# One core, eight cross-attention batches and sixteen routed encoder layers: another order of SyncE's DMA issues

## Chip, core and metric

One Trainium2 chip, one NeuronCore of it. The metric is device time in microseconds of one execution of the whole program. Engines are named as in the profile: PE (TensorE matmul; PEld its weight loads), DVE (VectorE), ACT (ScalarE), POOL (GpSimd), SP (SyncE, which here only issues DMAs; SPq in the rows is its sequencer).

## What is computed

`x` is 8 batches of 512 rows of 256. Stage A adds a causal multi-query cross-attention over 64 context rows. Stage B is a mixture of four encoder layers of which each batch takes two; the reference runs all four and masks:

```python
x = x + xattn(layernorm(x), ctx, ctx, W_q, W_k, W_v, W_o)          # 16 heads of 64, causal mask
def encoder_layer(x, ...):                                          # per expert, 16 heads of 16
    q, k, v = split(x @ iw.T + ib, 3)
    attn = softmax(q @ k.T / sqrt(16))                              # 512 x 512 per head
    x = layernorm(x + (attn @ v) @ ow.T + ob, n1w, n1b)
    ff = relu(x @ l1w.T + l1b) @ l2w.T + l2b                        # 1024 wide
    return layernorm(x + ff, n2w, n2b)
gate_logits = x.mean(axis=1) @ gate_w.T + gate_b                    # top 2 of 4 experts
out = x + einsum('be,ebsd->bsd', softmax(gate_logits) * top2_mask, [encoder_layer_e(layernorm(x)) for e])
```

## The kernel before

Stage A (up to about 375 us) goes over the batches in tiles of 128 rows. Stage B goes over 16 **pairs** (batch, expert), `PAIRS`, and each pair over 32 **steps** `s` (`STEPS`). A step takes two heads: PE makes scores transposed (`scores`, L1194, into `b_st`), ACT exponentiates them (L1396, `prob_b`), PE multiplies by v every other step (`times_v`, L1209, into `b_o`). PE also makes the row maxima eleven steps ahead (`maxima`, L1172, into `b_max`; DVE reduces them, L1562). The maxima of a **group** of four heads (eight steps) are turned on PE (`turn_maxima`, L1181), copied by ACT (L1341, `shift`), and one DMA (`shift_rows`, L987) puts them as an extra row into the q half of the stacks, so that the score matmul subtracts them. `scores` of step 8g cannot start before the shift of group g has landed.

When a group's `b_o` is complete, ACT copies it to `o_raw` (L1350), and SP takes it apart: `gather_o` sends the outputs (L964, `o_flat`) and, through `turn_sums`, the softmax sums (L970, `z_turned`). After two groups (one half c of the heads) DVE inverts the sums (`invert_sums`, L1618, at step 20 for c = 0, at step 4 of the next pair for c = 1). `inverses_out` (L976) writes them to DRAM, `inverses_back` (L983) reads them back spread over the rows (`rz_b`), and DVE multiplies (`divide`, L1624, at step 28 or at step 8 of the next pair).

During the steps of pair i, PE also does the output projection (from step 10, L1222), the hidden layer (L1247) and the second layer (L1263) of pair i-1, and the q, k and v projections (L1146, L1156) of pair i+1. `fill_stacks(g)` (six DMAs of 128 KB, L958) fills group g of the stacks with q and k of the pair ahead. `load_x2T` (L928, 1 MB), `load_w_out` (L932, 512 KB) and `load_x2` (L948, 512 KB) fetch what the next pair's projections need; `load_x2T` stands in even pairs only.

The names end without digits in some rows: `x_b` is the tile `x2_b`.

## Time and profile before

| | |
|---|---|
| time, median of 3 runs | 1829.85 us (1821.75 to 1830.94) |
| profiled execution | 1827.56 us, span 1825.8 us from first to last instruction |
| mean granted TensorE clock | 0.963 of 2.4 GHz |
| PE busy | 1677.3 us, 92% of the span |
| DVE / ACT / POOL busy | 73% / 54% / 35% |
| pairs 1 to 14 together | 460.75 to 1681.76 us of the span |

The profiled execution is 2.3 us under the median. Times in rows count from the start of the span. A pair is cut here at its first score matmul.

### The profile page before, as it was taken

What the parts mean: (1) busy time and instruction counts of PE and PEld (TensorE: products, weight loads), DVE (VectorE), ACT (ScalarE), POOL (GpSimd) and SP (SyncE); (2) the same over time, 40 slices, a digit from 0 to 9 for tenths busy, and PEclk for the clock granted to TensorE, in tenths of its full rate; (3) what the DMA queues carried; (4) which work ended last, traced back from release to release, by engine and by line L of the source; (5) the groups of instructions that cost most, each with busy time, mean ns of one, the idle gap of its engine ahead of it and who ended that gap; (6) DMA issues with size and microseconds to landing.
All of it is one profiled execution on the core that took longest, in us unless ns stands there. A gap on an engine that the chain in (4) does not pass through costs nothing.

```text
span 1825.8 us, 29249 instructions
## 1 busy us (share of the span) xinstructions
PE 1677.3 (92%) x10064; PEld 1007.6 (55%) x10064; DVE 1336.0 (73%) x2270; ACT 986.7 (54%) x1548; POOL 637.9 (35%) x596
## 2 busy tenths in 40 slices
PE   7999998887899999999999899999999998999977
PEld 2666665542464656465655555555656464645446
DVE  4899998765768676767777777777686877686724
ACT  3444444344565656556565566665656565656542
POOL 1455544610233333323243333333333233333234
PEclk9999999977999999999999999999999999999887
DMA  2455555755657575656566655657565667573431
GB/s 88 173 191 203 180 188 210 187 136 118 143 134 168 135 184 122 161 140 179 126 164 139 155 133 156 164 127 176 147 167 137 140 155 172 122 169 81 161 103 37
DMA packets 152871, 272.72 MB, mean 149 GB/s; under 512 B 24356, under 2 KB 63908, under 8 KB 150436
## 3 DMA queue, kind: packets, MB, share of 16 engines
q1 hardware_dynamic: 152740, 271.04, 57.1%
q8 instruction: 75, 1.23, 0.3%
q14 instruction: 56, 0.46, 0.1%
HBM read 164.54 MB, written 46.66 MB: 116 GB/s over the span
## 4 chain that ended last, share of the span: by engine, by line
PE 55%; DVE 16%; DMA 13%; issue 6%; ACT 5%; SPq 2%; POOL 2%; ACTq 0%; DVEq 0%; POOLq 0%
PE b_shared L1263 10%; DMA z_turned<-o_raw 8%; PE b_shared L1247 7%; PE b_st L1194 7%; PE b_o L1209 7%; DVE neg_max L1562 6%; PE a_bank L301 5%; PE b_max L1172 5%; PE a_scores L275 4%; DMA stack<-shift 2%; ACT prob_b L1396 2%; PE b_shared L1222 2%; DMA z_scratch<-rz_turned 1%; PE b_shared L1156 1%; PE b_shared L1146 1%
## 5 line engine op out<-in xcount | busy, mean ns | idle before, releaser
L1562 DVE TENSOR_REDUCE neg_max<-b_max 128x2 f32<-128x1024 f32 x507 | 620.3, 1223 | 288.7 <-PE b_max L1172 283.8
L1396 ACT ACTIVATE prob_b<-b_st 128x1024 f32<-128x1024 f32 x512 | 526.2, 1028 | 475.7 <-PE b_st L1194 474.5
L1446 POOL TENSOR_TENSOR rstd_b<-var_eps_b,minus_half 128x1 f32<-128x1 f32 x128 | 91.3, 713 | 564.2 <-DVE var_eps_b L1568 564.2
L1194 PE MATMUL b_st<-stack 49*128 49x512 f32 x1024 | 261.2, 506 | 23.8 <-DMA stack<-shift 13.8
L1209 PE MATMUL b_o<-prob_b,v_aug 128*32 128x512 f32 x2048 | 281.2, 622 | 0.1
L1172 PE MATMUL b_max<-stack 48*128 48x512 f32 x1014 | 232.5, 454 | 39.6 <-DVE neg_max L1562 36.7
L1194 PEld LDWEIGHTS b_st<-stack 49*128 49x128 f32 x1024 | 98.4, 187 | 240.8 <-ACT prob_b L1396 109.1
L1439 POOL TENSOR_TENSOR hid_parts<-hid_full,hid_parts 128x512 fp32r<-128x512 f32 x128 | 169.1, 1322 | 153.0 <-ACT hid_full L1380 153.0
L1263 PE MATMUL b_shared<-w,hid_parts 128*128 128x256 f32 x1536 | 202.3, 286 | 5.7 <-DVE act_parts L1593 4.8
L1263 PEld LDWEIGHTS b_shared<-w,hid_parts 128*128 128x128 f32 x1536 | 188.7, 191 | 23.0 <-issue 21.7
L1172 PEld LDWEIGHTS b_max<-stack 48*128 48x128 f32 x1014 | 99.0, 191 | 99.4 <-DVE neg_max L1562 82.0
L1427 POOL TENSOR_TENSOR qk_parts<-qk,qk_parts 128x512 fp32r<-128x512 f32 x64 | 86.9, 1359 | 177.8 <-ACT qk_parts L1335 177.8
L275 PE MATMUL a_scores<-G,xnT 128*128 (+1 forms) x256 | 117.1, 601 | 4.5 <-ACT VW L438 3.5
L301 PE MATMUL a_bank<-VW,attnT 128*128 128x256 f32 x512 | 119.9, 387 | 1.2 <-ACT attnT L392 0.3
L1373 ACT ACTIVATE hid_parts<-b_shared,b_hid 128x256 fp32r<-128x256 f32 x256 | 108.5, 483 | 20.8 <-PE b_shared L1247 20.8
L1247 PE MATMUL b_shared<-act_parts,w_a 128*128 128x256 f32 x768 | 112.7, 301 | 0.0
L1380 ACT ACTIVATE hid_full<-b_shared,b_hid 128x256 f32<-128x256 f32 x256 | 109.6, 495 | 0.0
L1247 PEld LDWEIGHTS b_shared<-act_parts,w_a 128*128 128x128 f32 x768 | 104.0, 205 | 7.3 <-DVE r L1582 3.7
L1146 PE MATMUL b_shared<-x2T_b,w_a 128*128 128x512 f32 x384 | 107.8, 418 | 0.0
L1247 PE MATMUL b_shared<-act_parts,w_b 128*128 128x256 f32 x768 | 105.3, 287 | 1.0 <-ACT hid_full L1380 0.5
L301 PEld LDWEIGHTS a_bank<-VW,attnT 128*128 128x128 f32 x512 | 95.5, 192 | 18.8 <-ACT attnT L392 4.1
L1222 PE MATMUL b_shared<-w_out,act_parts 128*128 128x256 f32 x384 | 72.4, 323 | 34.5 <-DVE r L1582 21.5
(126 smaller groups left out, 2085.2 us busy)
## 6 DMA issues: line engine op xcount, KB each, us to landing
stack<-qk_parts SPq DMA_DIRECT2D x384, 128.0 KB, 5.7
w_a<-w_scratch SPq DMA_DIRECT2D x32, 1024.0 KB, 5.7
w<-w_scratch SPq DMA_DIRECT2D x64, 512.0 KB, 5.5
w_scratch<-w_parts SPq DMA_DIRECT2D x48, 512.0 KB, 3.7
w_b<-w_scratch SPq DMA_DIRECT2D x16, 1024.0 KB, 6.8
w_full<-in_w_all SPq DMA_DIRECT2D x48, 256.0 KB, 3.9
rows<-in_rows SPq DMA_DIRECT2D x16, 768.0 KB, 5.3
x2T_scratch<-x2T_parts_a SPq DMA_DIRECT2D x8, 1024.0 KB, 4.4
```

The source lines that it names most:

```text
L275: last = pe.matmul(score_banks[t % 2][:, half * 512:(half + 1) * 512], xnT[:, t % 2, c, :], G[:, c, half * 8:half * 8 + 8, bass.ds(b, 1), ...
L301: last = pe.matmul(out_bank[:, 0:D], attnT[:, m, :], VW[:, m, :], start=(m == 0), stop=(m == M - 1))
L1146: last = pe.matmul(bank[:], w_a[:, a, c, u * P:(u + 1) * P], x2T[:, b, c, :], start=(c == 0 and (a, b) == (0, 0)), stop=(c == C - 1 and (a ...
L1172: last = pe.matmul(max_banks_of(n, m)[:, k, :], q_stack[stack_rows(h, 0), h // 2, qc * P:(qc + 1) * P], k_stack[stack_rows(h, 0), h // 2, ...
L1194: last = pe.matmul(st_banks[:, k, :], k_stack[stack_rows(h, 1), h // 2, kc * P:(kc + 1) * P], q_stack[stack_rows(h, 1), h // 2, :], start= ...
L1209: last = pe.matmul(o_bank[32 * j:32 * j + 32, :], v_aug[:, odd, kc, first:first + VW], prob[:, (s - 1 + j // 2) % RING, j % 2, :], start=( ...
L1247: last = pe.matmul(bank[:, m % 2 * D:(m % 2 + 1) * D], w_1[:, a, c, m % 4 * P:(m % 4 + 1) * P], act_parts[:, b, c, half * D:(half + 1) * D ...
L1263: last = pe.matmul(bank[:, 0:D], hid_parts[:, a, m, t * P:(t + 1) * P], w_2[:, b, m, :], start=(m == 0 and (a, b) == (0, 0)), stop=(m == M ...
L1380: last = act.activation(hid_full[:, n % 2, k * D:(k + 1) * D], bank[:, k * D:(k + 1) * D], ACT.Relu, bias=b_hid[:, m:m + 1])
L1396: act.activation(prob[:, s % RING, :, :].rearrange("p n q -> p (n q)"), st_banks[:].rearrange("p n q -> p (n q)"), ACT.Exp).then_inc(prob_ ...
L1439: pool.tensor_tensor(hid_parts[:, 1, 2 * q:2 * q + 2, half * D:(half + 1) * D], hid_full[:, n % 2, :].rearrange("p (m n) -> p m n", m=2), ...
L1562: dve.tensor_reduce(neg_max[:, g, qc, half:HG:2], max_banks_of(n, m)[:], X, ALU.max, negate=True).then_inc(max_done, 1)
```

## The change

It touches SP's program alone. No instruction is added or removed; the other engines' programs are the same.

- In the start-up of stage B, the fills of groups 2 and 3 of the first pair move from ahead of stage A's last stores to behind the first shift.
- Early in a pair, the shift of group 1 moves ahead of `inverses_back` of the pair before.
- In the middle of a pair, the gather of group 1, `inverses_out` of half 0, the shift of group 3 and `inverses_back` of half 0 move ahead of the loads of x turned, w_out and x2. The shift of group 3 comes between the two inverse DMAs, in pair 0 too.

```diff
                 load_qk(second)
+
+            def first_shift():
+                shift_rows(0, 0)
                 for g in (2, 3):
                     fill_stacks(g)
-
-            def first_shift():
-                shift_rows(0, 0)
                 taken(-1, V + 3)
                 load_v(expert_of(1, True))
...
                     inverses_out(i - 1, 1)
+                shift_rows(i, 1)
+                if before:
                     inverses_back(i - 1, 1)
-                shift_rows(i, 1)
...
                     load_sums(i - 1)
+                gather_o(i, 1)
+                inverses_out(i, 0)
+                shift_rows(i, 3)
+                inverses_back(i, 0)
                 if left > 2 and even:
                     load_x2T(i + 2)
                 if before:
                     taken(i, PROJ + 3)
                 load_w_out(e_here)
                 load_x2(i)
-                gather_o(i, 1)
-                if before == 0:
-                    shift_rows(i, 3)
-                inverses_out(i, 0)
-                inverses_back(i, 0)
-                if before:
-                    shift_rows(i, 3)
```

SP's program at the end of stage A, before: the first two rows are the end of the fills of group 3, then come stage A's last stores, and the last row is the shift of group 0 of pair 0.

```order
L958 DMA stack<-qk_parts 16x2x1024
L958 DMA stack<-qk_parts 16x4x512 x2
L183 DMA x_scratch<-x 128x256 [waits a_x2_ready]
L197 DMA w_scratch<-w_parts 128x1024 [waits a_piece_low] x2
L177 DMA out<-x 128x256 [waits a_x1_ready]
L183 DMA x_scratch<-x 128x256 [waits a_x2_ready]
L177 DMA out<-x 128x256 [waits a_x1_ready]
L183 DMA x_scratch<-x 128x256 [waits a_x2_ready]
L987 DMA stack<-shift 2x2x512 [waits b_shift_sb]
```

After, from the load that stood ahead of the twelve fills to the first of them:

```order
L920 DMA b_qk<-in_b_qk 128x4
L183 DMA x_scratch<-x 128x256 [waits a_x2_ready]
L197 DMA w_scratch<-w_parts 128x1024 [waits a_piece_low] x2
L177 DMA out<-x 128x256 [waits a_x1_ready]
L183 DMA x_scratch<-x 128x256 [waits a_x2_ready]
L177 DMA out<-x 128x256 [waits a_x1_ready]
L183 DMA x_scratch<-x 128x256 [waits a_x2_ready]
L987 DMA stack<-shift 2x2x512 [waits b_shift_sb]
L958 DMA stack<-qk_parts 16x2x1024
```

The stores follow the loads at once, and the 1.5 MB of fills stand behind the shift.

SP's program in the middle of pair 0, before. The first row is the end of the fills of group 1, the last row the beginning of those of group 2; what a row waits for stands in brackets.

```order
L958 DMA stack<-qk_parts 16x4x512 x2
L928 DMA x2T_b<-x2T_scratch 128x2048
L932 ISA
L932 DMA w_out<-w_scratch 128x1024
L948 DMA x_b<-x_scratch 128x4x256
L964 DMA o_flat<-o_raw 64x512 [waits b_o_sb]
L970 DMA z_turned<-o_raw 32x1x64
L987 DMA stack<-shift 2x2x512 [waits b_shift_sb]
L976 DMA z_scratch<-rz_turned 64x64 [waits b_z_inverted]
L983 DMA rz_b<-z_scratch 128x1x512 [waits b_rz_moved]
L958 DMA stack<-qk_parts 16x2x1024 [waits b_st_mm]
```

The same place after the change:

```order
L958 DMA stack<-qk_parts 16x4x512 x2
L964 DMA o_flat<-o_raw 64x512 [waits b_o_sb]
L970 DMA z_turned<-o_raw 32x1x64
L976 DMA z_scratch<-rz_turned 64x64 [waits b_z_inverted]
L987 DMA stack<-shift 2x2x512 [waits b_shift_sb]
L983 DMA rz_b<-z_scratch 128x1x512 [waits b_rz_moved]
L928 DMA x2T_b<-x2T_scratch 128x2048
L932 ISA
L932 DMA w_out<-w_scratch 128x1024
L948 DMA x_b<-x_scratch 128x4x256
L958 DMA stack<-qk_parts 16x2x1024 [waits b_st_mm]
```

The sums (L970) now stand right behind the fills of group 1, and 2 MB of loads stand behind the inverses. The shift (L987) has passed behind the wait for the inverses here; in all later pairs it stood behind both inverse DMAs and now stands between them.

SP's program early in a pair, before (here of pair 1; z_scratch holds the inverses in DRAM):

```order
L970 DMA z_turned<-o_raw 32x1x64
L944 ISA
L944 DMA w<-w_scratch 128x2x512
L976 DMA z_scratch<-rz_turned 64x64 [waits b_z_inverted]
L983 DMA rz_b<-z_scratch 128x1x512 [waits b_rz_moved,b_o_ready]
L987 DMA stack<-shift 2x2x512 [waits b_shift_sb]
```

And after:

```order
L970 DMA z_turned<-o_raw 32x1x64
L944 ISA
L944 DMA w<-w_scratch 128x2x512
L976 DMA z_scratch<-rz_turned 64x64 [waits b_z_inverted]
L987 DMA stack<-shift 2x2x512 [waits b_shift_sb]
L983 DMA rz_b<-z_scratch 128x1x512 [waits b_rz_moved,b_o_ready]
```

The shift no longer stands behind the wait for the inverses' write to DRAM (`b_rz_moved`); the read back now stands behind the wait for ACT's copy of the maxima (`b_shift_sb`).

## Rows read from the trace of the kernel before

**Rows 1.** Page: busy us (share of the span) and instructions of each engine.

```profile
PE 1677.3 (92%) x10064; PEld 1007.6 (55%) x10064; DVE 1336.0 (73%) x2270; ACT 986.7 (54%) x1548; POOL 637.9 (35%) x596
```

**Rows 2.** List of waits: engine, line, released by: us in total, times, longest.

```profile
PE b_st L1194 <- DMA stack<-shift: 13.8, 13, 4.5
```

**Rows 3.** Pairs 7 and 12, all 14 summed: us, busy, PEclk, DMA share, GB/s.

```profile
985.86:1075.78 89.92, 83.99 (x549) 50.05 (x546) 65.39 (x107) 52.20 (x80) 29.39 (x27) 0.96 0.61 146
1422.63:1508.02 85.39, 81.50 (x548) 48.87 (x545) 65.45 (x107) 52.08 (x80) 29.46 (x27) 1.00 0.64 154
sum 1221.01, PE 1154.63 PEld 694.10 DVE 907.56 ACT 729.61 POOL 409.68; mean PE 82.47 PEld 49.58 DVE 64.83 ACT 52.11 POOL 29.26
```

**Rows 4.** Timeline, start of stage B: start, us, what, [idle before <- releaser].

```profile
357.51 9.37 SPq L958 DMA_DIRECT2D stack<-qk_parts  x12
371.27 0.66 SPq L987 DMA_DIRECT2D stack<-shift  x1
376.18 1.21 DVE L577 TENSOR_REDUCE colsum<-x2T_a 128x2 f32<-128x1024 f32 x1
379.52 0.80 PE L1194 MATMUL b_st<-stack 49*128 49x512 f32 x2 [4.53 <-DMA stack<-shift]
380.79 1.23 DVE L1562 TENSOR_REDUCE neg_max<-b_max 128x2 f32<-128x1024 f32 x1 [3.40 <-PE b_max L1172]
```

**Rows 5.** Timeline, middle of pair 0.

```profile
422.13 0.58 ACT L1350 COPY o_raw<-b_o 128x512 f32<-128x512 f32 x1
434.75 0.55 DVE L1618 RECIPROCAL rz_turned<-z_turned 64x64 f32<-64x64 f32 x1 [8.27 <-DMA z_turned<-o_raw]
436.43 0.80 PE L1172 MATMUL b_max<-stack 48*128 48x512 f32 x2 [7.34 <-DVE neg_max L1562]
```

**Rows 6.** Timeline, early in pair 7.

```profile
999.35 0.50 SPq L976 DMA_DIRECT2D z_scratch<-rz_turned  x1
999.77 0.57 ACT L1341 CAST shift<-b_turn 4x512 fp32r<-4x512 f32 x1 [0.22 <-PE b_turn L1181]
1002.02 0.67 SPq L983 DMA_DIRECT2D rz_b<-z_scratch  x1
1002.74 0.59 SPq L987 DMA_DIRECT2D stack<-shift  x1
1005.95 0.50 PE L1194 MATMUL b_st<-stack 49*128 49x512 f32 x2 [1.63 <-DMA stack<-shift]
1007.97 0.68 DVE L1624 TENSOR_TENSOR o_flat<-o_flat,rz_b 128x512 f32<-128x512 f32 x1
```

**Rows 7.** Chain that ended last, near its end: start, us, what.

```profile
1773.73 3.98 DMA rz_b<-z_scratch
```

**Rows 8.** By line, fills of group 1 in pair 0: ns min/median/max, first, last start.

```profile
L958 SPq DMA_DIRECT2D stack<-qk_parts x6: 596/621/739, 419.2 to 422.7; - x6
...
DMA to landing us min/median/max: 4.5/5.3/5.8
```

**Rows 9.** Pair 0, steps 18 to 21 and 22 to 29: columns as in rows 3.

```profile
420.67:428.59 7.92, 6.19 (x41) 2.09 (x38) 4.02 (x4) 4.58 (x5) 0.00 (x0) 1.00 1.05 192
436.43:456.83 20.40, 17.43 (x64) 4.97 (x65) 10.40 (x9) 7.65 (x8) 0.00 (x0) 0.50 0.35 60
```

**Rows 10.** Timeline, pair 8 and first steps of pair 9.

```profile
1118.17 0.71 SPq L928 DMA_DIRECT2D x2T_b<-x2T_scratch  x1
1133.62 0.66 SPq L983 DMA_DIRECT2D rz_b<-z_scratch  x1
1163.74 1.66 PE L1146 MATMUL b_shared<-x2T_b,w_a 128*128 128x512 f32 x6
```

**Rows 11.** Page, DMA issues: count, KB each, median us to landing.

```profile
x2T_b<-x2T_scratch SPq DMA_DIRECT2D x8, 1024.0 KB, 8.9
```

**Rows 12.** Step 16 of pairs 11 and 12: columns as in rows 3.

```profile
1373.22:1378.88 5.66, 4.60 (x25) 4.02 (x24) 4.22 (x9) 1.51 (x2) 2.11 (x3) 0.70 0.84 231
1459.82:1463.97 4.15, 3.09 (x24) 2.51 (x24) 3.28 (x8) 1.51 (x2) 1.45 (x3) 1.00 0.68 196
```

## The prediction, made blind

> **What bounds the kernel now.** I read the page first: PE is busy 92% of the span, DVE follows well behind [rows 1]. So a gain must come out of PE's gaps or of PE's clock. The list of waits names few gaps with a DMA behind them: PE's score matmuls wait 13.8 us in all, 13 times, for the shift's DMA, 4.5 us the longest [rows 2]. Then I cut the stretch of pairs 1 to 14 at each pair's first score matmul: together 1221.0 us, but pair 12 takes 85.4 and pair 7 takes 89.9, with the same work [rows 3]. The pairs that wait little for a shift and keep the clock (2, 6, 10, 12, 14) come to 85.5 once their small waits are taken off; I take that as the floor, 14 of them as 1197, so 24 us stand above it. The reader is to see in [rows 3] that pair 7's granted clock is 0.96 and pair 12's 1.00: a wait costs its own length and sometimes a spell at 1.2 GHz after it. Last I read the two places of the start-up where PE stands longest: 4.53 us for the first shift [rows 4] and 7.34 us in the middle of pair 0 [rows 5].
>
> **Early in a pair (pairs 1 to 15).** In pair 7 ACT has the shift ready at 999.77 + 0.57 = 1000.34, and SP has sent the inverses out by 999.85. But SP then waits for their landing, issues the read back at 1002.02 and the shift only at 1002.74; PE, free from about 1004.32, starts at 1005.95, 3.21 us after the issue and after a gap of 1.63 [rows 6]. With the shift ahead of the read back it goes out at about 1000.4, and even with the same 3.21 us it lands at 1003.6, before PE wants it. So the gap closes wholly, and what is next on PE is its own work. The gaps of this kind are 13.8 less the first shift's 4.53, 9.3 us [rows 2, 4]: term A, 9.3. Pairs 4 and 7 also lost the clock behind it: pair 7 is 89.92 - 85.5 - 1.63 = 2.8 over the floor, pair 4 nearly the same: term B, 5.6. Bounds for A and B together: 8 (the shift still late in half of the pairs) and 15.
>
> What this moves back: the read back of the inverses now waits for ACT's shift. In pair 7 it does not get later (the shift is out by 1001.1, the inverses land at 1002.0). It takes 3.98 us where the chain shows it [rows 7], so it lands at 1006.0; DVE's division stands at 1007.97 without an idle time [rows 6], and would stand at 1006.3. That is 0.3 us to spare where the gap was largest, more elsewhere. I cost it at nothing; the rivals take up its cover.
>
> **Middle of pair 0.** The fills of group 1 go out until 422.7 + 0.6 and the last lands 5.8 us after its start, 428.5 [rows 8]. Before, 2 MB of loads and the gather queued behind them, and DVE got the sums at 434.75 after 8.27 us of idling, from 426.48; PE's next maxima waited 7.34 us for DVE [rows 5]. ACT's copy is ready at 422.71 [rows 5], so now the gather goes out right behind the fills, and its 136 KB land about 0.7 us after them (a fill of 128 KB takes a sixth of the fills' pace, some 0.9): 429.2. DVE still idles 2.7 us, 5.5 less, and so PE's gap shrinks to 1.8: term C, 5.5. Bounds 4 and 7.3. Behind the old gap PE ran at 1.2 GHz for eight steps in 20.40 us, 2.55 a step, against four steps in 7.92, 1.98 a step, at 2.4 GHz: 4.6 us [rows 9]. Gaps of 1.2 and 1.6 us cost pairs 4 and 7 the clock, so 1.8 us probably does so again; I count none of the 4.6.
>
> In later pairs the same move lets the sums land sooner, but PE shows no wait there that DVE's idling causes; no gain. The 2 MB now go out behind the read back. In pair 8 x turned left at 1118.17 and would leave after 1133.62, some 16 us later; its first reader starts at 1163.74 [rows 10], 28 us behind that, against 8.9 from issue to landing [rows 11]. w_out and x are read later still, beside the projections from step 10. The shift of group 3 passes one DMA wait and gains; in pair 0 it newly stands behind the inverses, goes out near 430.5 and has until step 24, two steps later. Cost nothing; without that cover the price is the overlap itself, some microseconds in every second pair.
>
> **Start of stage B.** The first shift goes out at 371.27 in either order, since ACT makes it then. Before, it lay behind 1.5 MB of fills, issued from 357.51 for 9.37 us, and the stores, and landed 8.2 us later [rows 4]. Now the stores go out some 9 us earlier, and the queue is nearly empty: with 3.2 us as in [rows 6] it lands at 374.5, before PE comes free at 374.99. PE starts 4.53 us earlier, but DVE is at its column sums until 377.39 and can take the next maxima 3.4 us earlier than before [rows 4]: term D, 3.4. Bounds 2 and 7 (the spell at 1.2 GHz here ending sooner). The fills take 9.4 us from 371.9; the first six are out by 376.6 and landed by 382.4. Their first reader is step 5, not before 375 + 5 x 1.98 = 385; the loads behind them have until step 8.
>
> **The clock in step 16.** With no wait to blame on the shift, step 16 takes 5.66 us in pair 11 and 4.15 in pair 12, granted clock 0.70 and 1.00 [rows 12]; PE's gap there is the same. Six pairs (1, 3, 5, 8, 11, 13) read like pair 11, all six among the nine that waited over 0.35 us for their shift; none of the other five does. With the waits gone I keep two of the six: term E, 4 x 1.5 = 6. Bounds: all 14 fall (12 lost), none falls (9 gained).
>
> **Sum.** 9.3 + 5.6 + 5.5 + 3.4 + 6.0 = 29.8 us. The profiled execution took 1827.56, so 1797.8; the median of the runs shown is 2.3 us over it, so **1800 us**.
>
> **Rivals.**
> - *The clock goes on falling.* Step 16 falls in twelve to fourteen pairs: E turns from +6 to -9 or -12, and the time is 1815 to 1818. For it: the gap that it follows stays. Against it: the five quiet pairs. Chance 0.15.
> - *Pair 0 keeps the clock.* If a gap of 1.8 us does not bring the clock down, C gains 4.6 more: 1795. For it: pair 7's is the only gap of that size in [rows 6] and comes with others near it. Against it: pair 7 did fall, behind 1.63 us. Chance 0.15. The Trainium skill ("TensorE: Matmul & The Clock Gate", section "Why this matters for your kernels") names long idle gaps between bursts of matmuls as what drops the clock; by that rule the old 7.34 us did it, the new 1.8 would not, and this rival's time comes out; pair 7 in [rows 3, 6] disagrees.
> - *The shift stays late.* It still stands behind the wait for z_inverted; were the sums inverted 2 us later than in [rows 6], A, B and E would be lost and C and D remain: 1821. Nothing that the change moves lies ahead of that gather. Chance 0.05.
> - *Slower: the division becomes the wait.* If the read back took over a microsecond more than 3.98, DVE would stop in front of its maxima in step 8 of every pair. If each such wait cost what pair 7's did, 14 pairs of 89.9 would make 1259 against 1221: +38 less C and D, 1859. It decides from 0.3 us in pair 7; the read back stays behind the same few DMAs as before, and that speaks against it. Chance 0.05.
> - *Late loads.* If x turned landed after its reader in the seven odd pairs from pair 3 on, at 5 us each, 35 us would eat all gains: 1835. The 28 us of [rows 10] against 8.9 [rows 11] speak against it. Chance 0.03. The Trainium skill ("DMA: Bandwidth & Descriptors", section "Rules for kernel authors") says to issue a load early and wait for it late; three loads are issued later here, so by that rule this is the rival to fear; the rows leave it 19 us.
>
> **Chances and range.** The forecast itself (1790 to 1812, with its terms between their bounds) has 0.57. The range is 1787 to 1816: the low end is 1800 less 4.6, 3 from E and about 5 from D and the start's clock; the high end lets step 16 fall in most pairs or closes half of A and B. Faster by over 0.5% means under 1820.7, slower over 1839.0, and 0.5% is about what a measurement of this kernel can tell from no change: the forecast, the first two rivals and some of the third are faster, 0.90; same 0.05; slower 0.05.
>
> **What the changed profile would show.** A: the wait of b_st for stack<-shift under 1 us in all, and pairs near 85.5. B: no clock under 0.99 in pairs but for step 16. C: DVE's idle time before the first L1618 near 2.7 us, PE's gap near 1.8. D: the first L1194 near 375. The division in step 8 without idle time. I am wrong if that division waits, if the qk projections of odd pairs wait for x turned, or if pairs stay near 87 with falls in step 16 or somewhere new.

## The result, and the profile after

The changed kernel takes 1799.92 us (median of 4 runs, 1798.04 to 1803.0) against 1826.41 us for the kernel before on the same chip: a ratio of 0.9859, 95% interval 0.984 to 0.9878. Run once more beside its variants it came to 1802.48 us and 0.9888 (0.9866 to 0.991). So the change brings 20 to 26 us. The profiled execution's span went from 1825.8 to 1796.3 us.

In the changed kernel the lines behind about L1094 are two lower: the score matmul L1194 is L1192, the maxima L1172 are L1170, DVE's reduction L1562 is L1560, the inverses L1618 are L1616, the division L1624 is L1622.

The page's row of busy times: PE does the same instructions in 13.6 us less [rows 1]; that part of the gain is the clock's.

```profile
PE 1663.7 (93%) x10064; PEld 1000.6 (56%) x10064; DVE 1337.1 (74%) x2270; ACT 987.2 (55%) x1548; POOL 639.5 (36%) x596
```

In the list of waits of the kernel before PE's scores had 13.8 us behind the shift [rows 2]. In that of the changed kernel no such line is left. What PE still waits for is DVE's reduction of the maxima; first the line of the kernel before, then that of the changed one (in us: total, times, longest):

```profile
PE b_max L1172 <- DVE neg_max L1562: 36.7, 68, 7.3
```
```profile
PE b_max L1170 <- DVE neg_max L1560: 32.3, 70, 1.9
```

The stretches of the changed kernel, cut at the first score matmul: pair 0, pairs 1 to 14, pair 15 with the tail, then pairs 5, 7 and 12. After the stretch and its length stand the busy times of PE, PEld, DVE, ACT and POOL, the granted clock, the DMA share and GB/s.

```profile
375.57:448.52 72.95, 61.84 (x316) 24.41 (x316) 48.58 (x62) 38.76 (x45) 7.50 (x5) 0.86 0.67 138
448.52:1652.90 1204.38, 1146.50 (x7621) 688.49 (x7618) 908.84 (x1477) 729.77 (x1120) 411.39 (x377) 1.00 0.63 150
1652.90:1796.30 143.40, 110.17 (x705) 73.24 (x702) 72.21 (x160) 64.61 (x112) 48.47 (x47) 0.86 0.34 105
792.35:880.64 88.29, 83.01 (x547) 50.12 (x545) 64.37 (x107) 52.19 (x80) 29.31 (x27) 0.98 0.63 149
966.03:1052.08 86.05, 81.81 (x548) 48.96 (x545) 65.23 (x107) 52.20 (x80) 29.45 (x27) 1.00 0.66 153
1394.43:1479.82 85.39, 81.51 (x549) 48.87 (x546) 65.32 (x107) 52.08 (x80) 29.45 (x27) 1.00 0.64 154
```

Pair 7 fell from 89.92 to 86.05 us, pair 12 stayed at 85.39 [rows 3]. All even pairs of 2 to 14 now stand at 85.4; 14 such pairs would be 1195.5. The 29.5 us of the two spans come from four places: the first score matmul stands 3.95 us earlier, pair 0 is 8.28 shorter, pairs 1 to 14 are 16.6 shorter, pair 15 and the tail 0.7.

The timeline early in pair 7 of the changed kernel (start, us, what):

```profile
979.45 0.50 SPq L976 DMA_DIRECT2D z_scratch<-rz_turned  x1
979.94 0.57 ACT L1339 CAST shift<-b_turn 4x512 fp32r<-4x512 f32 x1 [0.23 <-PE b_turn L1179]
980.54 0.61 SPq L987 DMA_DIRECT2D stack<-shift  x1
981.66 0.64 SPq L983 DMA_DIRECT2D rz_b<-z_scratch  x1
984.42 0.50 PE L1192 MATMUL b_st<-stack 49*128 49x512 f32 x2
986.46 0.68 DVE L1622 TENSOR_TENSOR o_flat<-o_flat,rz_b 128x512 f32<-128x512 f32 x1
```

SP issues the shift 0.03 us after ACT's copy ends, before 2.40 us after it [rows 6]. Its semaphore stands at 982.39, 1.85 us after the issue, and PE's scores start without an idle time. The read back comes behind it and the division stands without an idle time too.

The start of stage B and the middle of pair 0, for comparison with [rows 4] and [rows 5]:

```profile
372.59 0.69 SPq L987 DMA_DIRECT2D stack<-shift  x1
375.57 0.49 PE L1192 MATMUL b_st<-stack 49*128 49x512 f32 x2 [0.61 <-DVE neg_max L1560]
...
425.36 0.55 DVE L1616 RECIPROCAL rz_turned<-z_turned 64x64 f32<-64x64 f32 x1 [2.40 <-DMA z_turned<-o_raw]
427.03 0.79 PE L1170 MATMUL b_max<-stack 48*128 48x512 f32 x2 [0.47 <-DVE neg_max L1560]
```

The first scores come 2.98 us after the shift's issue in place of 8.25, and DVE, no longer the DMA, releases them. In the middle of pair 0 DVE idles 2.40 us in place of 8.27 and PE 0.47 in place of 7.34; in a second profile of the changed kernel it is 3.54 and 2.61.

### The profile page after: what moved, and what is told of

The parts are those of the page before. It is cut to its first block, busy times and chain, and to the rows that moved or that the text cites. A ratio compares the mean times of both kernels' runs of the same rounds, so it can differ in the third digit from the quotient of the medians.

```text
span 1796.3 us, 29249 instructions
## 1 busy us (share of the span) xinstructions
PE 1663.7 (93%) x10064; PEld 1000.6 (56%) x10064; DVE 1337.1 (74%) x2270; ACT 987.2 (55%) x1548; POOL 639.5 (36%) x596
## 4 chain that ended last, share of the span: by engine, by line
PE 67%; DVE 17%; issue 6%; DMA 5%; ACT 3%; SPq 1%; POOL 1%; DVEq 0%; POOLq 0%; ACTq 0%
PE b_shared L1261 10%; PE b_o L1207 9%; PE b_shared L1245 9%; PE b_st L1192 9%; PE b_max L1170 7%; DVE neg_max L1560 7%; PE a_bank L301 5%; PE a_scores L275 4%; DMA z_turned<-o_raw 3%; PE b_shared L1144 3%; PE b_shared L1220 2%; PE b_shared L1154 2%; PE b_turn L1179 1%; DVE act_parts L1591 1%; DVE r L1567 1%
## 5 line engine op out<-in xcount | busy, mean ns | idle before, releaser
L1560 DVE TENSOR_REDUCE neg_max<-b_max 128x2 f32<-128x1024 f32 x507 | 620.5, 1224 | 284.2 <-PE b_max L1170 279.8
L1192 PE MATMUL b_st<-stack 49*128 49x512 f32 x1024 | 258.8, 501 | 11.1 <-ACT prob_b L1394 10.1
L1170 PE MATMUL b_max<-stack 48*128 48x512 f32 x1014 | 231.6, 452 | 35.3 <-DVE neg_max L1560 32.3
L1192 PEld LDWEIGHTS b_st<-stack 49*128 49x128 f32 x1024 | 97.8, 185 | 224.1 <-ACT prob_b L1394 108.6
L1170 PEld LDWEIGHTS b_max<-stack 48*128 48x128 f32 x1014 | 97.5, 188 | 98.2 <-DVE neg_max L1560 80.6
L1425 POOL TENSOR_TENSOR qk_parts<-qk,qk_parts 128x512 fp32r<-128x512 f32 x64 | 88.3, 1381 | 166.0 <-ACT qk_parts L1333 166.0
```

The costliest lines, as they stand in the source:

```text
L1170: last = pe.matmul(max_banks_of(n, m)[:, k, :], q_stack[stack_rows(h, 0), h // 2, qc * P:(qc + 1) * P], k_stack[stack_rows(h, 0), h // 2, ...
L1192: last = pe.matmul(st_banks[:, k, :], k_stack[stack_rows(h, 1), h // 2, kc * P:(kc + 1) * P], q_stack[stack_rows(h, 1), h // 2, :], start= ...
L1560: dve.tensor_reduce(neg_max[:, g, qc, half:HG:2], max_banks_of(n, m)[:], X, ALU.max, negate=True).then_inc(max_done, 1)
```

## The experiments

Eleven runs. All kernels were profiled, and most timed beside the kernel before on the same chip; each ratio is to the kernel before on that chip, and the chips are not the same in all rows. "Above 1195.5" is what pairs 1 to 14 took beyond 14 quiet pairs; "waits" is what PE waited in these pairs in steps 6, 8 and 10 in idle times of 0.3 us or more; "falls" is the number of these pairs whose granted clock fell in step 16.

| kernel | first scores | pair 0 | pairs 1 to 14 | above 1195.5 | waits | falls | ratio of times (95%) |
|---|---|---|---|---|---|---|---|
| before | 379.5 | 81.2 | 1221.0 | 25.5 | 11.3 | 6 | 1 |
| before, second profile | 380.9 | 81.3 | 1218.7 | 23.2 | 14.7 | 4 | 1 |
| start of stage B alone | 379.7 | 79.6 | 1218.1 | 22.6 | 14.6 | 3 | 0.9983 (0.9964 to 1.0002) |
| middle block alone | 382.3 | 73.4 | 1214.7 | 19.2 | 13.0 | 4 | 0.9958 (0.994 to 0.9976) |
| early block alone | 380.5 | 81.4 | 1207.9 | 12.4 | 4.7 | 4 | 0.9911 (0.9887 to 0.9935) |
| changed | 375.6 | 73.0 | 1204.4 | 8.9 | 4.0 | 3 | 0.9859 (0.984 to 0.9878) |
| changed, second profile | 378.6 | 73.1 | 1206.8 | 11.3 | 5.6 | 4 | 0.9888 (0.9866 to 0.991) |
| loads later still | 378.9 | 75.2 | 1205.1 | 9.6 | 4.6 | 2 | 0.989 (0.9868 to 0.9912) |
| sums alone ahead | 377.2 | 75.3 | 1218.1 | 22.6 | 17.0 | 5 | 0.99 (0.9873 to 0.9927) |
| all loads behind | 373.8 | 78.1 | 1287.1 | 91.6 | other | other | 1.0333 (1.0296 to 1.0369) |
| rows alone between | 377.5 | 75.4 | 1195.3 | -0.2 | 1.1 | 0 | 0.986 (0.9836 to 0.9883) |
| the same, second time | 377.9 | 77.4 | 1195.8 | 0.3 | 0 | 1 | 0.9825 (0.9798 to 0.9852) |
| the same, read back first | 377.6 | 78.5 | 1202.4 | 6.9 | 3.2 | 2 | 0.9868 (0.984 to 0.9896) |

### The three edits apart

**Early block alone.** The kernel before with one line moved:

```diff
                     inverses_out(i - 1, 1)
+                shift_rows(i, 1)
+                if before:
                     inverses_back(i - 1, 1)
-                shift_rows(i, 1)
```

> Of the three edits only the one early in a pair: the shift of group 1 goes out ahead of the read back of the inverses. The theory (terms A, B and E belong to this edit alone): pairs 1 to 14 come to about 1204 us, as in the changed kernel, with PE's waits for the shift gone but for the first; pair 0 stays near 81 us and its first score matmul near 379.5; so 16 to 20 us faster than before, a time of 1807 to 1811. Rival: a part of what pairs 1 to 14 gained came from the block in the middle of a pair, which lets the sums of half 0 land sooner; then this kernel keeps five or more falls of the clock in step 16 and gains only 8 to 12 us, 1815 to 1819.

Measured: 1813.32 us (1811.48 to 1814.62), 13 us by the medians and 16 by the ratio. The stretches are pair 0 and pairs 1 to 14:

```profile
380.45:461.85 81.40, 65.87 (x318) 26.32 (x318) 46.49 (x60) 38.27 (x44) 5.13 (x4) 0.77 0.43 101
461.85:1669.75 1207.90, 1149.13 (x7622) 690.35 (x7618) 908.12 (x1477) 729.19 (x1120) 410.50 (x377) 0.99 0.63 150
```

Of PE's waits for the shift only the first remains:

```profile
PE b_st L1195 <- DMA stack<-shift: 5.3, 1, 5.3
```

The time lies between the two ranges; the places decide for the theory: pair 0 and the start are those of before, and pairs 1 to 14 gained 11 to 13 us, where the whole change brings 12 to 17. They stand 1 to 3.5 us above the changed kernel's two profiles. DVE still idles up to 3 us for the sums of half 0 here, so a microsecond or two may be the middle block's; the spread of the profiles does not let me tell.

**Middle block alone.** The kernel before with the block ahead of the loads:

```diff
+                gather_o(i, 1)
+                inverses_out(i, 0)
+                shift_rows(i, 3)
+                inverses_back(i, 0)
                 if left > 2 and even:
                     load_x2T(i + 2)
...
                 load_x2(i)
-                gather_o(i, 1)
...
```

> Of the three edits only the block in the middle of a pair: sums, inverses and shift of group 3 ahead of x turned, w_out and x. The theory: this edit shortens pair 0 alone, by 5.5 (without the clock) to 10 us (with it), and leaves the waits for the early shift at about 9 us and pairs 1 to 14 at 1219 to 1222; a time of 1817 to 1822. Rival one: DVE's shorter idling for the sums in the middle of later pairs also pays, and pairs 1 to 14 come to 1216 or less; a time near 1812. Rival two: pair 0's gain in the changed kernel hung on the start of stage B, and alone this edit brings under 3 us; a time over 1823.

Measured: 1819.8 us (1815.46 to 1825.82), 7 to 8 us faster. Pair 0, pairs 1 to 14, and PE's wait for the shift:

```profile
382.29:455.68 73.39, 61.98 (x317) 25.06 (x318) 46.55 (x60) 38.18 (x44) 5.13 (x4) 0.85 0.48 111
455.68:1670.39 1214.71, 1146.99 (x7620) 689.01 (x7617) 908.47 (x1477) 729.17 (x1120) 409.02 (x377) 0.99 0.63 149
```
```profile
PE b_st L1191 <- DMA stack<-shift: 13.9, 12, 5.3
```

Pair 0 gives 7.8 us, and the waits for the early shift stay at 13.9 less 5.3, 8.6 us: the theory. Pairs 1 to 14 came out 4 to 6 us shorter than in the two profiles of before, with the waits as long, but no fall outside step 16. The first rival wanted 1216 or less, and has that number; its time of 1812 did not come.

**Start of stage B alone.**

```diff
-                for g in (2, 3):
-                    fill_stacks(g)
 
             def first_shift():
                 shift_rows(0, 0)
+                for g in (2, 3):
+                    fill_stacks(g)
```

> Of the three edits only the one at the start of stage B: fills of the second pair's groups 2 and 3 behind the first shift. The theory: the first shift lands about 2 us after its issue in place of 8, PE's first score matmul stands at 375 to 376, and all that follows is as before: 3 to 4.5 us faster, a time of 1822 to 1824. Rival: the fills that now go out later stand in the queue ahead of the sums in the middle of pair 0, DVE idles there the longer by what the start gained, and the time is that of before within 1 us.

Measured: 1824.84 us (1818.35 to 1829.21), 1.8 us by the medians and 3 by the ratio, with an interval that reaches nothing; the range of 1822 to 1824 is missed. In the profile the wait of 4 to 5 us ahead of the first scores is gone: they come 3.0 us after the shift's issue, against 8.25 [rows 4]. But ACT had the shift ready only at 376.65 in this execution, 5 us later than in the one of before. Pair 0 is no longer than before, so the rival (the queue takes the gain back in the middle) is not borne out; a gain of 3 us is at the limit of what these times can tell.

The three ratios add up to 27 us; both measurements together give 26 and 20. Within the intervals nothing speaks for an interaction.

### The second profiles

> The changed kernel once more, unedited, beside its variants, and a second profile of it. The theory: 1798 to 1803 us; the parts that hang on no clock repeat (no wait for the early shift, pair 0 at 73 us), and it is open which pairs lose the clock in step 16. If a fall follows from a wait of 0.6 us or more in step 6, pairs 3, 5 and 13 fall again, and no others; if what decides is where the execution happens to stand, other pairs fall, two to five of them.

> The kernel before once more, for a second profile: do the same pairs lose the clock in step 16? If a fall follows from the wait for the shift, pairs 1, 3, 4, 5, 7, 8, 9, 11 and 13, which waited over 0.35 us in the first profile, hold all falls again; if not, the falls change places between two executions of one kernel, and the number of them as well.

Measured: 1802.48 us, falls in pairs 3, 7, 10 and 14 in place of 3, 5 and 13; of before (1825.65 us in one run) falls in pairs 1, 5, 7 and 10 in place of 1, 3, 5, 8, 11 and 13. So most falls change their pairs from one execution to the next, and in the second profile of before pair 10 fell, which the expectation had among the quiet ones (it waited 1.37 us for its shift this time). The waits in step 6 stay in the odd pairs and change in size: 2.5 and 6.4 us in all in the two profiles of before, 4.2 and 4.6 in those of the changed kernel.

### What holds up the sums

In pair 5 of the changed kernel (timeline) the sums of half 1 are issued at 799.90, DVE idles 2.53 us for them, and PE then 1.45 us in step 6:

```profile
799.90 0.70 SPq L970 DMA_DIRECT2D z_turned<-o_raw  x1
806.23 0.55 DVE L1616 RECIPROCAL rz_turned<-z_turned 64x64 f32<-64x64 f32 x1 [2.53 <-DMA z_turned<-o_raw]
...
808.09 0.49 PE L1170 MATMUL b_max<-stack 48*128 48x512 f32 x2 [1.45 <-DVE neg_max L1560]
```

Ahead of them in the queue stand a store, the rows of bias (768 KB) and a quarter of w_2 (512 KB).

**Sums alone ahead.** The changed kernel, and:

```diff
+                    gather_o(i - 1, 3)
                     load_rows(e_last)
                     load_w_2(e_last, 0)
-                    gather_o(i - 1, 3)
                     load_w_2(e_last, 1)
```

> The changed kernel, and in it the sums of the last pair's half 1 are gathered ahead of the rows of bias and the first quarter of w_2. In the changed kernel DVE idles 1.7 to 2.5 us for these sums in pairs 1, 3, 5 and 13, PE then waits 0.6 to 1.5 us for maxima in step 6, and three of those pairs are the ones whose clock still falls in step 16. The theory: the queue ahead of the sums is what holds them, and the fall follows the wait in step 6; with the sums ahead DVE does not idle there, no odd pair waits over 0.4 us in step 6, the falls in pairs 3, 5 and 13 vanish and pairs 1 to 14 come to 1197 to 1201; a time 3 to 8 us under the changed kernel's, 0.981 to 0.984 of before. Rival one: the sums land sooner but the falls come from PE's own short gaps near step 16; then one to four falls stay and the gain is under 2 us. Rival two: the rows or w_2, now behind the sums, land late for feed forward, and it is slower than the changed kernel.

Measured: 1811.32 us (1806.07 to 1815.9), 9 to 11 us above the two medians of the changed kernel, which were taken on other chips; by the ratios it is 2 to 7 us, and the intervals touch. The traces tell the two apart: pairs 1 to 14 are 11 to 14 us longer. Pair 8, timeline:

```profile
1070.41 0.67 SPq L970 DMA_DIRECT2D z_turned<-o_raw  x1
1071.29 0.36 SPq L941 DMA_DIRECT2D rows<-in_rows  x1
1071.84 1.46 SPq L944 DMA_DIRECT2D w<-w_scratch  x2
1074.47 0.55 DVE L1616 RECIPROCAL rz_turned<-z_turned 64x64 f32<-64x64 f32 x1
1075.09 0.53 SPq L976 DMA_DIRECT2D z_scratch<-rz_turned  x1
1079.68 0.63 SPq L983 DMA_DIRECT2D rz_b<-z_scratch  x1
1083.28 1.52 DVE L1622 TENSOR_TENSOR o_flat<-o_flat,rz_b 128x512 f32<-128x512 f32 x1 [0.34 <-DMA rz_b<-z_scratch]
1085.99 0.51 PE L1170 MATMUL b_max<-stack 48*128 48x512 f32 x2 [1.07 <-DVE neg_max L1560]
```

None of the three cases. The sums do land 2.2 us after their issue, DVE does not idle for them, and the wait in step 6 is gone. But the loads now stand between the sums and the inverses: the write of the inverses takes 4.5 us to landing here, the read back goes out that much later, and DVE stops at the division in all 14 pairs, 0.1 to 2.7 us. Each time PE waits a microsecond or more in step 10: 17.0 us in all. That is the wait that the prediction's slower rival named, and its price: these pairs come to 1218, not to the 1259 of that rival, since a wait of 1.07 us costs 0.9 us where the clock holds.

PE's wait is 1.07 us in 11 of the 14 pairs, whether DVE stopped 0.1 us or 1.1. The traces show why. GpSimd's subtraction for the q and k parts (L1425) is due at the same time. Where nothing stops the division, L1425 starts up to 0.24 us behind it and takes 1.6 to 1.8 us; where it starts first it takes 1.29, and the division waits for its end. Pair 14 of the changed kernel shows both orders. In its first profile the division starts first and takes 0.69 us, and L1425 takes 1.78:

```profile
1587.32 0.69 DVE L1622 TENSOR_TENSOR o_flat<-o_flat,rz_b 128x512 f32<-128x512 f32 x1
1587.37 1.78 POOL L1425 TENSOR_TENSOR qk_parts<-qk,qk_parts 128x512 fp32r<-128x512 f32 x1 [0.29 <-ACT qk_parts L1333]
```

In its second profile the read back landed a little later, DVE stopped 0.05 us for it, L1425 started first and took 1.29 us, the division took 1.82, and PE waited in step 10:

```profile
1590.88 1.29 POOL L1425 TENSOR_TENSOR qk_parts<-qk,qk_parts 128x512 fp32r<-128x512 f32 x1 [0.32 <-ACT qk_parts L1333]
1590.89 1.82 DVE L1622 TENSOR_TENSOR o_flat<-o_flat,rz_b 128x512 f32<-128x512 f32 x1
...
1593.90 0.50 PE L1170 MATMUL b_max<-stack 48*128 48x512 f32 x2 [1.07 <-DVE neg_max L1560]
```

In all 15 cases of the thirteen profiles in which L1425 starts first and the division while it runs (12 of them in this run), the division ends 0.55 us after L1425 does. So the cover of the division has an edge: 0.05 us too late costs PE as much as 0.9 us.

**Rows alone between.** The changed kernel, and:

```diff
                     fill_stacks(3)
+                    gather_o(i - 1, 3)
...
-                    if before >= 3 and not even:
-                        store_sums(i - 2)
                     load_rows(e_last)
-                    load_w_2(e_last, 0)
-                    gather_o(i - 1, 3)
-                    load_w_2(e_last, 1)
                     inverses_out(i - 1, 1)
                 shift_rows(i, 1)
                 if before:
                     inverses_back(i - 1, 1)
+                    if before >= 3 and not even:
+                        store_sums(i - 2)
+                    load_w_2(e_last, 0)
+                    load_w_2(e_last, 1)
```

> The changed kernel, and in it the sums of half 1 go ahead of the rows of bias, and the store and the first two quarters of w_2 go behind the read back; only the rows stand between sums and inverses. The theory: the sums land about 2.2 us after their issue in every pair, the inverses, with 0.8 MB ahead in place of 1.8 MB, about 2 us after theirs, the read back 0.5 us or more ahead of the division; so neither PE's wait in step 6 of the changed kernel nor that in step 10 of the run with the sums alone ahead is left, and pairs 1 to 14 come to 1195 to 1201 with at most two falls in step 16: 1789 to 1796 us. Rival one: falls do not hang on the wait in step 6, three to seven pairs go on falling, 1797 to 1803. Rival two: the rows alone hold up the inverses, the division waits 0.3 us or more in most pairs, 1804 or more.

> The run with sums ahead and only the rows between, unedited, beside the one with the read back ahead: 1792 to 1802 us. By the theory that the division's small margin is what spreads its times, this second profile shows one to four pairs with a wait in step 10 and as many falls of the clock; by the rival it shows none, as the first nearly did.

Measured: 1797.71 us (1791.9 to 1802.38), beside 1802.48 of the changed kernel on the same chip; the second time 1790.85 (1788.2 to 1802.39). Pairs 1 to 14 of the two profiles:

```profile
452.91:1648.19 1195.28, 1140.35 (x7621) 683.88 (x7618) 913.19 (x1477) 729.22 (x1120) 410.66 (x377) 1.00 0.62 152
```
```profile
455.37:1651.19 1195.82, 1142.05 (x7621) 685.43 (x7617) 910.83 (x1476) 729.24 (x1120) 411.61 (x377) 1.00 0.62 151
```

In its mechanism the theory holds: no wait in step 6, and 25 of the 28 pairs within 0.1 us of 85.4. There is one wait in step 10 (pair 6, 1.07 us, in the first profile) and one fall (pair 1, right behind pair 0's stretch at 1.2 GHz, in the second). The division has only 0.1 to 0.8 us to spare, less than I expected. The first median missed the range of 1789 to 1796; the second lies in it, and just under the 1792 to 1802 that stood for the repeat. Its times spread over 14 us; by the second profile's expectation the division's margin was to be the reason, and that is not seen, since with no wait at all in step 10 the span was 4 us longer than in the first, from a slower pair 0 and tail. What sets those two from one execution to the next stays open.

**The same, read back first.** By my expectation the inverses land about 1.5 us before the shift is ready once the sums are early, so it looked free to put the read back ahead again:

```diff
                     inverses_out(i - 1, 1)
+                    inverses_back(i - 1, 1)
                 shift_rows(i, 1)
                 if before:
-                    inverses_back(i - 1, 1)
```

> The run with sums ahead and only the rows between, and in it the read back goes ahead of the shift again, as in the kernel before. With the sums early, the inverses land about 1.5 us before ACT has the shift, so the read back needs no shift to wait for it. The theory: the division, which had 0.1 to 0.8 us to spare there, has 1 to 2; no wait in step 10 in any pair, no wait for the shift in any pair either, no fall in step 16; pairs 1 to 14 at 1195 to 1197 and a time of 1790 to 1796. Rival one: the read back is issued so near to the shift that the shift lands late in some pairs, PE waits 0.3 us or more for it in four or more pairs, 1798 or more. Rival two: the spread of the run with the rows between comes from the clock alone, and the time is the same within 1.5 us.

Measured: 1802.84 us (1791.26 to 1806.81), beside 1790.85 with the shift first. The waits of this kernel, and pair 7:

```profile
PE b_st L1192 <- DMA stack<-shift: 4.5, 6, 1.4
```
```profile
986.54 0.58 ACT L1339 CAST shift<-b_turn 4x512 fp32r<-4x512 f32 x1 [0.23 <-PE b_turn L1179]
987.36 0.66 SPq L983 DMA_DIRECT2D rz_b<-z_scratch  x1
988.07 0.59 SPq L987 DMA_DIRECT2D stack<-shift  x1
991.33 0.50 PE L1192 MATMUL b_st<-stack 49*128 49x512 f32 x2 [0.91 <-DMA stack<-shift]
```

My theory fell and the first rival holds. Behind the read back the shift takes 2.8 to 3.5 us from issue to landing (3.21 in pair 7); ahead of it 1.85. The premise was off as well: the inverses land 0.75 us before ACT's copy ends in most pairs, and 0.2 to 0.6 us after it in pairs 1, 4 and 7. In the pairs where SP issues the shift without delay it lands just as PE wants it; where it is issued 0.4 to 1.4 us late, PE waits 0.8 to 1.4 us (pairs 1, 4, 7 and 15).

### How late may a load go

**Loads later still.** The changed kernel, with x turned, w_out and x behind the fills of step 24:

```diff
-                if left > 2 and even:
-                    load_x2T(i + 2)
                 if before:
                     taken(i, PROJ + 3)
-                load_w_out(e_here)
-                load_x2(i)
...
                     fill_stacks(2)
+                if left > 2 and even:
+                    load_x2T(i + 2)
+                load_w_out(e_here)
+                load_x2(i)
```

> The changed kernel, and in it x turned, w_out and x go out later still, behind the fills of group 2 in step 24. It asks how much was to spare when the change put these loads back by a step. The theory: x turned goes out some 15 us later in even pairs, its first reader in the next pair stands 20 us behind that and a load takes about 9; nothing waits, and the time is the changed kernel's, 1797 to 1804. Rival, by the rule that a load is to be issued early: the loads now fall together with the fills of groups 2 and 3 and with w_v, and PE waits for x turned or for the stack in odd pairs, 5 us in seven pairs: 1830 or more.

Measured: 1803.5 us (1800.23 to 1807.38) beside 1802.48: no change, the theory. In pair 8 x turned left at 1129.7, took 8.3 us to landing, and pair 9 read it at 1144.27:

```profile
L928 SPq DMA_DIRECT2D x2T_b<-x2T_scratch x1: 594/594/594, 1129.7 to 1129.7; - x1
...
DMA to landing us min/median/max: 8.3/8.3/8.3
```
```profile
1144.27 1.64 PE L1144 MATMUL b_shared<-x2T_b,w_a 128*128 128x512 f32 x6
```

6 us to spare, 22 in the changed kernel. What did come late in pairs 3, 7 and 11 is the next pair's first shift, which stands behind these loads in the queue (0.4 to 0.7 us).

**All loads behind.** The changed kernel, with store, rows and w_2 behind the read back:

```diff
                     fill_stacks(3)
-                    if before >= 2:
-                        sp.wait_ge(acc_ready, (i - 1) * T)
-                    if before >= 3 and not even:
-                        store_sums(i - 2)
-                    load_rows(e_last)
-                    load_w_2(e_last, 0)
                     gather_o(i - 1, 3)
-                    load_w_2(e_last, 1)
...
                     inverses_back(i - 1, 1)
+                    if before >= 2:
+                        sp.wait_ge(acc_ready, (i - 1) * T)
+                    if before >= 3 and not even:
+                        store_sums(i - 2)
+                    load_rows(e_last)
+                    load_w_2(e_last, 0)
+                    load_w_2(e_last, 1)
```

> The changed kernel, and in it sums, inverses, shift and read back of the early block all go ahead of the store, the rows of bias and the first two quarters of w_2. The theory: the chain of the sums is quick now (sums 2.2 us from issue to landing, inverses 1.8), DVE stands still for none of it; but the rows go out some 11 us later than in the changed kernel, where GpSimd reads them about 7 us behind their landing, so they land 3 to 4 us late, GpSimd's low parts come late behind its adding of the rows, and PE's projections in step 10 wait 2 to 4 us in every pair: 1815 to 1850 us. Rival: GpSimd has more to spare than that, and the kernel is at 1790 to 1797.

Measured: 1885.09 us (1878.29 to 1892.4), 83 us slower than the changed kernel's median. Pair 6, timeline:

```profile
929.19 0.35 SPq L941 DMA_DIRECT2D rows<-in_rows  x1
934.32 2.37 POOL L1449 TENSOR_TENSOR x_b<-x_b,rows 128x1024 f32<-128x1024 f32 x1 [3.94 <-DMA rows<-in_rows]
937.87 1.26 POOL L1430 TENSOR_TENSOR act_parts<-o_flat,act_parts 128x512 fp32r<-128x512 f32 x1
939.19 0.80 PE L1220 MATMUL b_shared<-w_out,act_parts 128*128 128x256 f32 x2 [3.16 <-POOL act_parts L1430]
```

The mechanism is the expected one, the size is not: PE waits 63.1 us in 15 pairs (3.2 to 6.0 each), and the granted clock of pairs 1 to 14 drops to 0.95, which I had left out.

## Why the prediction was right, and where it was off

The forecast was 1800 us, and the median is 1799.92; the parts of the gain, however, are not all of the size that I added up, and one cover that I costed at nothing did not hold everywhere.

- **A, the shift waits (9.3 us): as forecast.** All are gone, in the early block alone too (9.3 and 8.3 us in the two profiles of before). The landing was mis-sized on the safe side: 1.85 us, not 3.21. The 3.21 of [rows 6] was the price of standing behind the read back, as the last experiment on the order shows; so the edit acts twice, by an earlier issue and by a faster landing.
- **B and E, the clock (5.6 and 6.0 us): too large.** Pairs 1 to 14 gained 16.6 us where A, B and E make 20.9; between the second profiles it is 11.9. The step that failed is "With the waits gone I keep two of the six": the waits were not all gone. PE also waits in step 6 for maxima when the sums of half 1 come late, 2.5 us in all in the profile that I read and 4.2 in that of after. I had read only the wait that carried a DMA's name, and the falls were three, then four. Step 16 as it is now, in pairs 5 and 6 of the changed kernel:

```profile
831.28:836.67 5.39, 4.33 (x23) 3.66 (x22) 4.22 (x9) 1.51 (x2) 2.11 (x3) 0.73 0.81 233
917.83:921.98 4.15, 3.09 (x24) 2.51 (x24) 3.28 (x8) 1.51 (x2) 1.45 (x3) 1.00 0.72 206
```

  The same two kinds as in [rows 12]. That falls hang on waits is borne out over all profiles but that with all loads behind: the clock fell in step 16 in 31 of 85 pairs that had waited over 0.3 us in steps 6, 8 or 10, in 5 of 39 directly behind such a pair, and in 2 of 44 others. One of these two had waited elsewhere (pair 11 of the run with loads later still, 0.7 us for its first shift). The other is pair 1 of the second run with the rows alone between, right behind pair 0's stretch at 1.2 GHz, and the only one of the 28 pairs of that kernel, in which the waits are taken away. Which of the pairs that wait will fall is not settled: it changes with the execution.
- **C, the middle of pair 0 (5.5 us): too small here, right in the mean.** Pair 0 gave 8.3 and 8.2 us, and 7.8 in the middle block alone. In the six later profiles, with the same order up to the read back, it took 75 to 78.5, a gain of 2.7 to 6.1; over all nine the mean gain is 5.7. The term that was mis-sized is the spell at 1.2 GHz, of whose shortening I counted none of 4.6 us: its length changes with the execution. In the three shorter pairs the clock was back by step 25 to 27, in the six others only in step 30 or later. In the first profile of the changed kernel DVE's idle time came as worked out (2.40 us against 2.7), but PE's gap shrank to 0.47, not 1.8: the clock fell in step 21, ahead of the gap, and PE's own matmuls at half clock filled the time. In the second the clock held until the gap, which was 2.61 us, and fell behind it. Steps 18 to 21 and 22 to 29 of the first:

```profile
417.16:425.77 8.61, 6.87 (x40) 2.17 (x36) 4.43 (x5) 4.57 (x5) 0.00 (x0) 0.91 0.87 142
425.77:445.04 19.27, 15.70 (x71) 4.85 (x70) 11.60 (x11) 9.25 (x10) 0.00 (x0) 0.69 0.69 173
```

  From the first maxima behind the gap to the first scores of step 30 it is 18.0 us (427.03 to 445.04) in place of 20.9 (436.43 to 457.28; [rows 9] end 0.45 earlier). So 2.8 of the 4.6 us came in here, and 1.1 went on slower steps ahead of the gap. The rival that pair 0 keeps the clock happened in none of the nine. By the Trainium skill ("TensorE: Matmul & The Clock Gate", section "Why this matters for your kernels") it is a long idle gap between matmuls that drops the clock, and the short gap would have kept it. The trace disagrees: the clock fell here with no gap over 0.73 us in steps 17 to 22.
- **D, the first shift (3.4 us): as forecast.** From the issue to the first scores 5.3 us less, then DVE is the limit; by step 18 the pair stands 3.5 us earlier (420.67 to 417.16). Alone it measured 1.8 to 3 us, not safely apart from nothing. When ACT has the shift varies by execution: 371.2 to 373.2 in four profiles with the fills ahead, 370.8 to 376.7 in nine with the fills behind, and the first scores stand at 380.8 and at 377.4 in the mean, 3.4 us apart. Whether the later shift is chance or comes of the moved fills was not tried.
- **What was costed at nothing: the division's cover failed in one pair of 28.** In the first profile the division stands without idle time in pairs 1 to 14, 0.1 to 1.6 us after the landing of the read back (1.15 in pair 7, where I had 0.3). Pair 14 has the 0.1, and no division of any run starts sooner than 0.12 us after that landing, so nothing was left there. In the second profile DVE did stop in pair 14, for 0.05 us; the division fell behind GpSimd's L1425, PE waited 1.07 us, the clock fell in step 16, and the pair took 87.51 us. By the prediction's own sign ("I am wrong if that division waits") this step missed: the rival's wait exists, rare and cheaper than the rival had it. That the cover is thin the run with the sums alone ahead shows as well: 4.5 us in place of 1.7 for the inverses, and it was gone in all 14. x turned leaves 16 us later in pair 8, as worked out, and 22 us are left after its landing. The Trainium skill ("DMA: Bandwidth & Descriptors", section "Rules for kernel authors") says to issue a load early and wait for it late. For x turned the trace shows no price, even with 14 us more of delay; for the rows of bias, moved by 12 us together with the store and w_2, it shows 83 us. What decides is the reader's distance, which the timeline gives.

The spans fell by 29.5 us (forecast 29.8), but between the second profiles by 24.7 and in the ratios by 26 and 20. The sum was made from one execution of the kernel before in which the clock fell eight times in pairs 1 to 14; in the next it fell six times. That the median came out at 1800 is in part luck, of errors that cancel: 4 us too much in the pairs, 3 too little in pair 0 as it ran here, and a base of 1829.85 us that further runs put at 1823 to 1827. As a ratio the forecast was 0.984, at the lower end of the first interval and below the second.

## What to carry to other kernels

A wait on the issuing engine is paid by the DMA behind it, and a large DMA ahead of a small one is paid by the small one's reader: order a queue by how soon each landing is read, and let large loads fill the time in which the issuer waits for a compute engine anyway. After each move look at the next link of the same chain (sums, inverses, read back, division): with the sums ahead but the loads in the next place the stall had only moved one link. A margin is to be counted against what starts next on the other engines, as the division's against GpSimd's L1425. And when a clock that falls is part of the forecast, take it from several executions, or forecast the waits and call the rest a spread.

## What the runs showed of the hardware

An 8 KB transfer on SP's queue (the shift) landed 1.85 us after its issue with no read back just ahead of it, 2.7 to 3.6 us behind one broadcast read back of the same queue, and 8.2 us behind 1.5 MB of fills [rows 4]. The Trainium skill ("DMA: Bandwidth & Descriptors", section "Queues, rings and completion order") has each DMA engine take the descriptors of one queue in the order of the ring; the traces agree, since what stands ahead delays the landing, by the figures above.

GpSimd's L1425 and DVE's division, both with two inputs in SBUF, did not run side by side: whichever started second took longer, 1.82 us in place of 0.69 or 1.78 in place of 1.29 in pair 14 of the two profiles of the changed kernel.

The granted clock need not fall where PE waits. In the changed kernel's second profile it fell in step 16 of pair 10, which waited for nothing in steps 6 to 10, and held in pair 9 just before it, which waited 0.90 us in step 6. A wait of 1.07 us made a pair 0.9 us longer where the clock held (86.27 against 85.39 us, in the run with the sums alone ahead) and some 2 us longer where it fell (87.4 to 87.5).
